# First layer's router on rows that are not yet normalized, with a column-centred matrix

### What is the reference?

```python
h = tokens(x)                                   # patch embedding, class token, times position
h = h + attention(layernorm(h))                 # softmax over the query axis
xt = layernorm(h)                               # (x - mean) / sqrt(var + 1e-5), no gain and no bias
sel = sigmoid(xt @ expert_sel.T)                # 32 experts
sel_val, sel_idx = top_k(sel, 2)
h = h + sum over the two of sel_val * (relu(xt @ keys[e]) @ values[e])
h = h + decayed_context(layernorm(h)); h = h + moe(layernorm(h))     # second layer
```

### What was edited?

The first layer's router no longer reads normalized rows. A matrix `centered` is made once at the start (each column of the router matrix less its mean over the 128 features), and r2 multiplies the transposed, not normalized tokens `h1T`, which TensorE reads already for b2, by it. Layer normalization multiplies a row by a positive factor `rs`, which doesn't change the order of its logits; the factor is applied to the two top values (`scaled`) before the exponential of the gate. The transposes r1 and their copy are gone for the first layer, and logits have their own place in PSUM (`pair[1]`), with a semaphore `lg_read`. Three embedding tiles come ahead of b1 in place of two, one split and one plain in place of two split ones between a1 and b2, and four in place of five behind b2, where r2 now stands. On VectorE the logits are copied before `r1_apply`, the top eight and one-hots stay behind a3, and `scaled` follows them; in the last step everything up to the one-hots comes before `r1_apply`, and the gate comes last. The second layer's router keeps its order and work.

```diff
+        routed = {l.name: pair[2][0:l.rows, 0:TILES * l.E] for l in (L0, L1)}
+        logits = {"L0": pair[1][0:L0.rows, 0:TILES * L0.E], "L1": routed["L1"]}
+        sel_sums = pair[2][:, 2 * BANK - L0.E:]
...
+        centered = sb("centered", [D, L0.E])
...
+                pe.wait_ge(S["L0"].lg_read, g)
...
                 pe.wait_ge(s.rows0_ready, g + 1)
-                if l is L1:
-                    pe.wait_ge(s.rank_read, g)
+                pe.wait_ge(s.rank_read, g)
                 T_from_tok(lambda t: rows_of(l, g, h)[:, t, 0, 0:D], 2, l.rows).then_inc(s.x2T_ps, 1)
 
             def r2(l, g, h, j):
                 s = S[l.name]
-                pe.wait_ge(s.x2T_ready, g + 1)
+                if l is L1:
+                    pe.wait_ge(s.x2T_ready, g + 1)
+                else:
+                    pe.wait_ge(h1T_ready, g + 1)
+                    pe.wait_ge(consts_dve, 2)
                 for t in range(TILES):
-                    mm = pe.matmul(pair[2][0:l.rows, t * l.E:(t + 1) * l.E], x2T[l.name][:, t, :], selT[l.name][:, :],
-                                   start=True, stop=True)
+                    of_tile = x2T[:, t, :] if l is L1 else h1T[:, t * ROWS:(t + 1) * ROWS]
+                    mm = pe.matmul(logits[l.name][:, t * l.E:(t + 1) * l.E], of_tile,
+                                   selT["L1"] if l is L1 else centered[:, :], start=True, stop=True)
                 mm.then_inc(s.lg_ps, 1)
...
-                tiles(0, 2)
+                tiles(0, 3)
                 b1(g, h, j)
                 if ahead_a:
                     a1(g + 1, o, jo)
                 if g == FIRST_AT:
                     first_counts(L0)
-                tiles(2, 4)
+                tiles(3, 5)
                 b2(g, h, j)
-                tiles(4, 9)
+                r2(L0, g, h, j)
+                tiles(5, 9)
                 if g == FIRST_AT:
                     first_places(L0)
                 if ahead_a:
@@ -996,10 +1013,7 @@
                 tiles(9, 11)
                 if ahead_a:
                     a3(g + 1, o, jo)
-                r1(L0, g, h, j)
-                if ahead_a:
                     a4(g + 1, o, jo)
-                r2(L0, g, h, j)
                 tiles(11, KT)
...
+            pe.matmul(sel_sums, ones[:, :], selT["L0"], start=True, stop=True).then_inc(sel_ps, 1)
...
-                    act.activation(w.eg[:, :, :], w.top8[:, :, 0:TOP], ACT.Exp, scale=-1.0).then_inc(s.eg_ready, 1)
+                    act.activation(w.eg[:, :, :], w.eg[:, :, :], ACT.Exp, scale=-1.0).then_inc(s.eg_ready, 1)
...
-                r1_x2T(L0, g, h, j)
...
+            def r2_top(l, g, h, j):
+                s = S[l.name]
+                st = routing_steps[l.name]
+                E, w, p = l.E, W[l.name], l.rows
+                if l is L0:
+                    dve.wait_ge(s.lg_read, g + 1)
+                else:
+                    dve.wait_ge(s.dveR, st.all())
                 dve.wait_ge(s.eg_ready, g)
                 past(dve, dve_passed)
                 for t in range(TILES):
                     ins = dve.max(w.top8[:, t, :], w.lg[:, t, 0:E])
-                if l is L0:
-                    ins.then_inc(s.top_ready, 1)
-                    dve.wait_ge(s.top_ready, g + 1)
-                else:
-                    ins.then_inc(s.dveR, st.one())
-                    dve.wait_ge(s.dveR, st.all())
+                ins.then_inc(s.dveR, st.one())
+                dve.wait_ge(s.dveR, st.all())
...
+            def scaled(g):
+                w = W["L0"]
+                dve.tensor_tensor(w.eg[:, :, :], w.top8[:, :, 0:TOP], LNB.rs[:, :, None].to_broadcast([ROWS, TILES, TOP]),
+                                  ALU.mult).then_inc(S["L0"].top_ready, 1)
...
-                if ahead_a:
-                    a1_apply(g + 1, o, jo)
+                if not ahead_a:
+                    r2(L0, g, h, j)
+                    st = r2_top(L0, g, h, j)
+                    r1_apply(L0, g, h, j)
+                    scaled(g)
+                    r3(L0, g, h, j, st)
+                    r3_slots(L0, g, h, j, st)
...
+            dve.wait_ge(sel_ps, 1)
+            dve.scalar_tensor_tensor(centered[:, :], sel_sums, -1.0 / D, selT["L0"], ALU.mult, ALU.add).then_inc(consts_dve, 1)
```

More of the change, by code:

```diff
@@ L221, in __init__ @@
         self.rows1_ready = sem(f"{n}_rows1_ready")
-        self.x2T_ps = sem(f"{n}_x2T_ps")
-        self.x2T_ready = sem(f"{n}_x2T_ready")
+        if n == "L1":
+            self.x2T_ps = sem(f"{n}_x2T_ps")
+            self.x2T_ready = sem(f"{n}_x2T_ready")
+        else:
+            self.lg_read = sem(f"{n}_lg_read")
         self.lg_ps = sem(f"{n}_lg_ps")
@@ L350, in build @@
         rows = [r[0:ROWS] for r in rows_all]
-        x2T = {"L0": toks[1][:, :, :].rearrange("p t d -> p (t d)")[:, 0:GT].rearrange("p (t n) -> p t n", t=TILES),
-               "L1": XT[:, 0:TILES * WIDE].rearrange("p (t n) -> p t n", t=TILES)}
+        x2T = XT[:, 0:TILES * WIDE].rearrange("p (t n) -> p t n", t=TILES)
         slots = [sb(f"slots{h}", [128, TILES, TOP], U32) for h in range(3)]
@@ L456, in build @@
         x_hi0_ready, split0 = sem("x_hi0_ready"), sem("split0")
+        sel_ps = sem("sel_ps")
         consts_in = sem("consts_in")
@@ L801, in b1 @@
                 pe.wait_ge(S["L0"].rank_read, g)
+                pe.wait_ge(S["L0"].htok_ready, g)
                 for i in range(GI):
@@ L830, in r3 @@
                 pe.wait_ge(s.oh_ready, g + 1)
-                out_ = pair[2][0:p, 0:TILES * l.E].rearrange("p (t e) -> p t e", t=TILES)
+                out_ = routed[l.name].rearrange("p (t e) -> p t e", t=TILES)
+                if l is L0:
+                    pe.wait_ge(s.htok_ready, g + 1)
                 pe.matmul(out_, before16[0:p, 0:p], w.ohs[:, :, 0:l.E], start=True, stop=False,
@@ L845, in tables @@
                 pe.wait_ge(s.slot_ready, l.groups)
+                pe.wait_ge(s.htok_ready, l.groups)
                 table, column = snap[l.name], ones16[0:l.rows, 0:1]
@@ L1195, in r1_x2T @@
                 act.wait_ge(s.x2T_ps, g + 1)
-                copy(x2T[l.name][:, :, :],
+                copy(x2T[:, :, :],
                      pair[2][:, 0:TILES * 128].rearrange("p (t r) -> p t r", t=TILES)[:, :, 0:l.rows])\
@@ L1377, in mid_step @@
                     powers(one_of(g + 3), one_of(g + 2), g + 4)
-            act.wait_ge(consts_dve, 2)
+            act.wait_ge(consts_dve, 3)
             act.preload_act_table_set("natural_log_exp_and_others")
@@ L1480, in newton @@
                 dve.wait_ge(step, st.all())
-            NA, NBB, NR = 6, 1, {"L0": 11, "L1": 14}
+            NA, NBB = 6, 1
+            routing_steps = {l.name: Steps(0) for l in (L0, L1)}
             def e0(g, h, j):
@@ L1549, in r1_apply @@
                 ln = second[l.name]
-                newton(ln, Steps(NR[l.name] * g), s.dveR, s.guessB, g + 1)
+                newton(ln, routing_steps[l.name], s.dveR, s.guessB, g + 1)
                 if l is L0:
@@ L1565, in r2 @@
                 s = S[l.name]
-                st = Steps(NR[l.name] * g + 3)
+                st = routing_steps[l.name]
                 E, w, p = l.E, W[l.name], l.rows
                 dve.wait_ge(s.lg_ps, g + 1)
-                logit = pair[2][0:p, 0:TILES * E].rearrange("p (t e) -> p t e", t=TILES)
+                logit = logits[l.name].rearrange("p (t e) -> p t e", t=TILES)
                 if l is L0:
-                    dve.tensor_copy(w.lg[:, :, 0:E], logit).then_inc(s.dveR, st.one())
+                    dve.tensor_copy(w.lg[:, :, 0:E], logit).then_inc(s.lg_read, 1)
                 else:
@@ L1630, in r3 @@
                 dve.wait_ge(s.rank_ps, g + 1)
-                rk = pair[2][0:p, 0:TILES * E].rearrange("p (t e) -> p t e", t=TILES)
+                rk = routed[l.name].rearrange("p (t e) -> p t e", t=TILES)
                 for k in range(TOP):
@@ L1762, in front_step @@
                 r1(L0, g, h, j)
-                if ahead_a:
-                    a1_apply(g + 1, o, jo)
+                if not ahead_a:
[5 more added lines that the diff above has]
+                    r3_slots(L0, g, h, j, st)
+                    r2_gate(L0, g, h, j, st)
+                    return
+                a1_apply(g + 1, o, jo)
+                r2(L0, g, h, j)
                 r1_apply(L0, g, h, j)
@@ L1769, in front_step @@
                     first_places(L0)
[L1770 to L1773, removed]
+                a2(g + 1, o, jo)
+                a3(g + 1, o, jo)
+                st = r2_top(L0, g, h, j)
+                scaled(g)
                 r2_gate(L0, g, h, j, st)
-                if ahead_a:
-                    a4(g + 1, o, jo)
+                a4(g + 1, o, jo)
                 r3(L0, g, h, j, st)
@@ L1780, in front_step @@
                 r3_slots(L0, g, h, j, st)
-                assert st.n + 3 == NR["L0"], st.n
                 if g == FIRST_AT:
@@ L1947, in mid_step @@
                     first_counts(L1)
```

(7 more changed lines are left out.)

### What does the profiler show before the change?

One profiled execution on the slowest core, in us unless ns is written; L12 is line 12 of the kernel. 1 busy time (PEld: TensorE's weight loads), 2 busy tenths in 40 slices (PEclk: granted clock), 3 DMA queues, 4 the chain that ended last, 5 costly groups with the idle time before them and its releaser, 6 DMA issues.

```text
span 1279.1 us, 21968 instructions
## 1 busy us (share of the span) xinstructions
PE 977.4 (76%) x6140; PEld 820.8 (64%) x6140; DVE 870.8 (68%) x3376; ACT 511.0 (40%) x1358; POOL 673.2 (53%) x622
## 2 busy tenths in 40 slices
PE   6999999999998446676667636665516999999992
PEld 2677767776766435565556626565516999989992
DVE  1688888888898544555557747666634777778774
ACT  1455455445544211111124415454413555555551
POOL 1056567666764445455554654566462444445543
PEclk9999999999999656767778767676757999999996
DMA  9856665666531425555587534443135777779875
GB/s 375 310 184 219 224 221 182 223 219 226 180 115 26 122 73 163 155 161 162 164 270 235 174 122 131 156 131 143 59 123 183 233 242 246 250 236 313 294 264 203
DMA packets 118668, 246.60 MB, mean 193 GB/s; under 512 B 20915, under 2 KB 85937, under 8 KB 112401
## 3 DMA queue, kind: packets, MB, share of 16 engines
q1 hardware_dynamic: 78016, 191.53, 45.2%
q0 software_dynamic: 18592, 34.68, 8.1%
q10 hardware_dynamic: 21936, 18.98, 4.9%
HBM read 201.68 MB, written 45.43 MB: 193 GB/s over the span
## 4 chain that ended last, share of the span: by engine, by line
PE 35%; DVE 25%; issue 16%; SPq 7%; another core or an unknown queue 7%; ACT 4%; DMA 4%; ACTq 1%; POOL 0%; DVEq 0%; POOLq 0%
PE ps L953 7%; PE ps L934 7%; PE ps L737 3%; PE ps L804 3%; SPq L599 2%; PE ps L788 2%; SPq L597 2%; DVE xin L1864 2%; SPq L590 2%; DVE xin L1838 2%; PE ps L776 1%; PE ps L822 1%; DVE idx L1593 1%; PE ps L734 1%
## 5 line engine op out<-in xcount | busy, mean ns | idle before, releaser
L2069 POOL DMA_INDIRECT lists_L<-rows,slots x250 | 281.4, 1126 | 204.0 <-issue 173.2
L2097 POOL DMA_INDIRECT results_L<-xin x145 | 143.7, 991 | 156.0 <-DVE xin L1864 111.9
L2097 POOL DMA_INDIRECT results_L<-xin,place x146 | 143.4, 983 | 122.2 <-DVE xin L1864 77.0
L737 PE MATMUL ps<-xin,w_emb 128*128 128x512 f32 x292 | 137.6, 608 | 10.2 <-DMA w_emb<-in_w_main 8.4
L953 PE MATMUL ps<-xin,QK 128*128 128x128 f32 x838 | 122.0, 299 | 13.6 <-DVE xin L1864 6.3
L953 PEld LDWEIGHTS ps<-xin,QK 128*128 128x128 f32 x838 | 112.6, 212 | 16.1 <-issue 9.6
L934 PE MATMUL ps<-x_hi,x_lo 128*128 128x256 f32 (+1 forms) x324 | 98.7, 305 | 12.1 <-DVE x_lo L1832 7.4
L913 PE MATMUL ps<-ident,xin 128*128 128x128 f32 x291 | 69.4, 323 | 44.7 <-DMA xin<-lists_L 41.1
L1140 ACT ACTIVATE h0T<-ps 128x256 f32<-128x256 f32 x73 | 28.0, 383 | 187.6 <-PE ps L913 87.5
L953 PE MATMUL ps<-xin,UH 128*128 128x128 f32 x648 | 94.9, 294 | 9.7 <-DVE xin L1864 4.2
L1274 ACT ACTIVATE QK<-ps,xin 128x256 f32<-128x256 f32 x164 | 64.3, 476 | 84.7 <-PE ps L934 83.3
(11 more groups left out here) (310 smaller groups left out, 2472.5 us busy)
## 6 DMA issues: line engine op xcount, KB each, us to landing
xin<-in_x_main SPq DMA_DIRECT2D x48, 1536.0 KB, 6.8
xin<-in_w_L SPq DMA_DIRECT2D x81, 578.0 KB
xin<-in_w_L SPq DMA_DIRECT2D x98, 128.0 KB
xin<-lists_L SPq DMA_DIRECT2D x64, 132.0 KB
xin<-in_w_L ACTq DMA_DIRECT2D x65, 128.0 KB
xin<-in_difference SPq DMA_DIRECT2D x13, 640.0 KB
xin<-in_distance SPq DMA_DIRECT2D x13, 640.0 KB
x_hi<-results_L SPq DMA_DIRECT2D x11, 640.0 KB
```

Source lines behind the costliest of these rows:

```text
L737: mm = pe.matmul(psE[h], w_emb[:, k, :], xin[h][c][:, n, :], start=(k == 0), stop=False, skip_group_check=True)
L2069: pool.indirect_dma_start(out=lists[l.name], out_offset=bass.IndirectOffsetOnAxis(ap=slots_of(l, g, h)[:, t, k:k + 1], axis=0), in_=buf[:, ...
L2097: pool.indirect_dma_start(out=results[l.name], out_offset=bass.IndirectOffsetOnAxis(ap=where, axis=0), in_=yblk[u][:, q, :], in_offset=Non ...
```

### How long did it take before?

| | us |
|---|---|
| time, median of 3 runs | 1274.52 (1270.51 to 1276.47) |
| the profiled execution | 1280.9, its span 1279.1 |
| granted clock of TensorE, mean | 0.847 of full speed |
| 60 to 150 us: busy PE, DVE, ACT, POOL | 88.3, 79.2, 50.1, 54.1 of 90 |
| 250 to 350 us: busy PE, DVE, ACT, POOL | 98.1, 89.0, 52.2, 67.4 of 100 |
| 350 to 400 us | 47.1, 45.4, 24.1, 33.3 of 50 |
| 400 to 450 us | 30.6, 32.0, 14.3, 20.9 of 50 |

### What happened to the run time?

Run time went up by 0.79%.

The changed kernel took 1285.50 us (median of 21 runs, 1277.99 to 1292.63) against 1274.95 us of the kernel before (21 runs beside them): ratio 1.0079, 95% interval 1.0057 to 1.0101. It is slower by 0.8%, and above the predicted range.

What follows compares the result with a forecast made beforehand. The prediction took GpSimd's scatters and subtraction, then VectorE's one-hots and routing, to bound the first stage. +4.7 us in steps, +0.3 at the start, about -5 and -0.6 at the end gave -0.6: 1274 us, range 1267 to 1281.

Steps and rivals of the forecast that it cites:

- GpSimd's chain of scatters and subtraction: First stage: ten scatters, then the x_lo subtraction, said to close the 25.3 us step, with VectorE's one-hots ending behind it.
- The scatters as a chain of fixed length: First-stage step: scatters begin 1.1 us after the slots, subtraction follows; reading logits earlier only lengthens VectorE's stand at the one-hots.
- Scaling behind the one-hots: First-stage loop: 0.17 us for scaling plus about 0.25 waiting for ScalarE's exponential, so a step grows by 0.43 us.
- TensorE's saving: First-stage step: five transposes, 0.44 us, leave TensorE, and a copy leaves ScalarE; neither said to be in the loop.
- The last two steps: End of first stage, no embedding hiding the router: about -5 us in the last step, -0.6 us in the one ahead.
- +4.7 (eleven steps): First stage: growth of 0.43 us a step over the eleven steps with the subtraction that run at this pace, +4.7 us.
- +0.3 for the start: Start of the kernel: said to grow by about 0.3 us, marked as an estimate.
- The rival that was named: Drain's gain lost as scatters and tables behind it wait for something else; each step loses 0.6 us: 1281 us; slower 0.13.

### Why the kernel got slower, and where the prediction failed

**The main cause.** The kernel got slower by 0.8% because the steps of its first stage grew from 25.36 to 26.18 us (median), 8.9 us in twelve steps: work moved into a loop of VectorE and GpSimd. The loop runs from the write of the slots over VectorE's work up to the end of its 3.35 us x_lo subtraction, three scatters that follow it, GpSimd's own 4.6 us subtraction, the one-hots held until that ends, and the rest of the routing to the next slots. 0.46 us of the growth is the scaling with the exponential behind the one-hots: with the scaling left out (and the logits copied late) that part measured 3.73 us in place of 4.18, a step 25.60 in place of 26.18, and the kernel's ratio was 1.0000 in place of 1.0079. (On the chip of that run a kernel with steps of 26.19 us had 1.0038, with an overlapping interval, so the step is the firmer evidence.) The other 0.39 us lies ahead of x_lo: with the copy of the logits put back behind it a step was 0.2 us shorter, and with the tiles in the old order undisturbed steps were 0.16 us shorter. With both put back, and the scaling early, that part was 0.26 us shorter (9.84 in place of 10.10); the 0.13 that is left has no run of its own.

**Which engine sets the step.** The prediction named GpSimd's chain of scatters and subtraction, with the one-hots held until it ends. The second half holds: the one-hots ended 0.42 us behind the subtraction in both kernels. It is the rule of the Trainium skill's page "SBUF — State Buffer", section "Who interferes with whom": VectorE and GpSimd share one port pair, taken as a lock for a whole instruction, and a VectorE instruction with two operands in SBUF contends with a GpSimd instruction that reads SBUF. The traces agree: with the scaling moved ahead of the one-hots, that product of ten elements for each row took 3.70 us beside the subtraction, and 0.16 us behind it.

**The scatters as a chain of fixed length: wrong.** The prediction said that the scatters begin 1.1 us after the slots and the subtraction follows them, so whatever VectorE does ahead of the one-hots is only a longer or shorter stand. But the eighth scatter is held by x_lo and ends 0.87 us behind it, before (3.36 us long) and after (3.63 us). So VectorE's time from the slots to x_lo is in the loop, and the copy of logits and the later read of values and tokens, which the forecast put at nothing, cost 0.39 us a step. This is the step that failed: 0.43 us a step forecast, 0.82 measured. That section of the Trainium skill's page infers the other way for such an instruction: a tensor_tensor takes only the read interface, while the writing of descriptors needs the write interface. In these traces a scatter beside x_lo took 3.1 to 4.0 us before and after the change, in place of 0.99, and the measurement decides.

**Scaling behind the one-hots: right.** The forecast was +0.43 us; the part measured +0.46. Scaling earlier is no way out: the kernel with it ahead of the one-hots took 1309.9 us. That small product with two SBUF operands then takes the hold in their place, which makes a step 27.0 us, and five steps took 29.5 to 31.5, each with TensorE partly at the lower clock and with a stall of ScalarE of 2.2 to 3.6 us whose cause is open.

**TensorE's saving: right.** The five transposes (0.44 us) were said to lie off the path. TensorE now waits 0.68 us for the one-hots' sum, and its busy time in 30 us fell from 29.53 to 27.97 with nothing gained: no kernel without the transposes had a step with its embedding under 25.5 us.

**The last two steps: mis-sized.** The forecast was -5 us in the last step, for logits that no longer wait for the normalized rows, and -0.6 in the one ahead; measured were -1.5 and -0.1. The wait of 4.32 us for the logits went, but VectorE stood still for 2.21, 1.24 and 0.87 us between indices and one-hots, 4.32 us in all, which took most of it back. With VectorE's old order in the last step the stall was there too (1.90 and 0.51 us), so the order isn't its cause; the cause is not known.

**The sum.** Forecast +4.7 (eleven steps), +0.3 for the start (an estimate with no row behind it) and -5.6, together -0.6 us. Measured +8.9 (twelve steps), +0.9 and -1.5, together +8.3 in the trace to the last slots, 10.5 in the medians; of the 2 us between them no trace shows the place. So the steps and the last two steps each missed by about 4 us, in the same direction. The rival that was named (each step loses 0.6 us and the gain at the end doesn't pay, 1281 us) came nearest, but not by its mechanism: it had the gain lost in scatters and tables behind the last step, and it was lost in VectorE's stall within it.

### What carries over to other kernels?

Where VectorE and GpSimd overlap, find in the trace which instruction is held and by which, and draw the loop through both engines: work counts as free only between two holds, not "ahead of the last one". Here the first product of two SBUF tiles on VectorE beside GpSimd's 4.6 us subtraction took the hold, however small it was, while maxima and indices ran beside it at their usual pace. So what isn't held is put ahead of it, and a scaling that needs an answer from ScalarE behind it is paid in full. Taking work off an engine that only waits gained nothing here, and in three kernels with less to do for TensorE its clock fell in the midst of the stage.

### What did the runs show of the hardware?

- A GpSimd indirect DMA issued beside VectorE's 3.35 us subtraction of two SBUF tiles took 3.1 to 4.2 us in place of 0.99 and ended about 0.9 us behind it, in all kernels. One issued during a 0.70 us product of two SBUF tiles took 1.2 to 1.5 us and also ended 0.9 us behind it. I had taken only GpSimd's arithmetic to contend.
- A VectorE product of 104x10 elements took 3.70 us beside GpSimd's subtraction.
- VectorE or ScalarE stood still for 2 to 4 us at a time, released by what the profile calls "remote", with their inputs ready as far as program and trace show: VectorE in the last step of all seven kernels without the transposes, ScalarE in the long steps of the two kernels with the scaling ahead of the one-hots. The cause is open.
- TensorE's granted clock went to its lower level for about 3.4 us after TensorE had worked 5.66 of 7 us (tiles in the old order), and around a stretch in which it worked 1.48 of 4 us (scaling early). Steps that began so took about 1 us more, and 2.5 to 5 us more where a stall of ScalarE of over 2 us came on top in the kernels with the scaling early. In the kernel with the old order of the last step the clock stayed low from 392 to 402 us, while TensorE was busy throughout. The kernel before and the changed one show full clock up to 410 and 420 us.
